# Keys and values of three context groups: projected in the first layer, or during the second attention

## The chip, the cores and the metric

The kernel runs on one core of one Trainium2 chip. The metric is device time in microseconds, from one launch to its end, as the median of several executions. The engines are TensorE (PE, with its weight loads shown apart as PEld), VectorE (DVE), ScalarE (ACT), GpSimd (POOL) and SyncE (SP), which here only issues DMAs. Each has its own instruction stream and runs it in order; they meet at semaphores.

## What is computed

Two layers over `x` (16 sequences of 128 tokens, 256 wide) with a context of the same shape. Cut to what matters here:

```python
x = x + xattn0(layernorm(x), ctx, ctx)      # one head of 256; keys and values: context and own tokens
x = x + moe(layernorm(x))                   # 2 of 16 experts a token, and 2 shared experts
x = x + xattn1(layernorm(x), ctx)           # 16 query heads, 4 key/value heads of 8, rotary positions
x = x + ternary_ffn(layernorm(x))
# xattn1: k = rope(Wk @ ctx + bk); v = Wv @ ctx + bv; softmax(q k / sqrt(8)) v, then Wo
```

The keys and values of `xattn1` depend on the context and on weights alone, so they may be made at any time before they are used.

## The kernel before

The 16 sequences are four groups (`g`, 0 to 3) of four. One list, `PIECES`, names all pieces of work in order; each engine walks it and issues its share of each piece, so the list fixes the order on every engine. It has three parts.

`front()` is the first attention. Group by group: transpose (`xt`), project (`q`, `k`, `v`), scores (`s`), transpose the probabilities (`pt`), `at`, `o`, then layer norm (`rows1`), routing (`xt2`, `route`, `gates`, `rank`, `spot`). Pieces of neighbouring groups are interleaved. Beside them ACT and POOL split the expert weights into two halves (`high`), and POOL sends rows to scratch memory sorted by expert (`scatter`).

`kv1(g)`, also in `front()`, makes keys and values of group `g` for the second attention: on PE 8 matmuls for keys (`wk1`, `wk1r`, 4 each) and 8 for values (`wv1`; an f32 matmul is counted twice in the trace), reading the context tile that the first attention has in SBUF; on DVE two operations on the keys (line 1601) and one on the values (line 1605). `split_keys(g)` is five POOL operations (lines 867 to 875), which split the keys into three bf16 terms, and then a DMA to scratch. In the SP queue the same piece also holds the loads of the context, the store of the normalised rows, and for the last group the row loads of the first experts.

`experts()` runs 40 units: 10 shared ones, 24 pairs of routed blocks, 6 shared ones. Among them are `tails` and `pos`, which finish the sorted positions, and `ct`, `abs`, `wsum`, `quant`.

`attention()` is the second attention with the last feed-forward part between. It has 32 steps `s`, eight to a group. In a step PE makes four pairs of score tiles for the row maxima (`max`, four matmuls each, DVE reduces them at line 1884), and from step 3 on four tiles `st` of transposed scores, which ACT exponentiates (line 1063), and the products with the values (`pv`). `mt` transposes the maxima, `stack` sends them by four small DMAs on ACT's queue (`mlo`, `mhi`) into the query tiles; an `st` of a new pair waits for them. `around(s)` puts side work behind each quarter of a step: `combine` (expert outputs fetched by the gather DMAs of POOL, line 908), `q1` and its split, `keys(g)` (14 DMAs of a group's keys from scratch), gathers.

PSUM banks are handed out in rings by `Ring`, in order of the list. `main`, with seven banks, serves front and experts; in the second attention `max` has banks 0 to 2, `st` banks 3 to 6 (two at a time), `pv` bank 7. A tile waits until the previous owner of its banks is emptied (`room`).

Of the kernel before, what the change touches and what calls it, by code (L numbers as in the profile page):

```python
# [16 lines left out]
P = 128  # L17
# [80 lines left out]


# [16 lines left out]
def front():  # L116
# [31 lines left out]
def experts():  # L148

    among = {0: [("turned",), ("total",)], 1: [("starts",), ("keys", 0)], 2: [("blocks",), ("rowsin",)], 3: [("ct", 1)], 4: [("abs", 0)], 5: [("wsum", 0)], 6: [("ct", 2), ("tails",)],  # L150
             7: [("pos",)], 18: [("raw", 1)], 20: [("abs", 1), ("ct", 3)], 22: [("wsum", 1)], 30: [("raw", 2)]}
# [4 lines left out]
    among[LATE] = [("wsum", 2)]  # L156
    among[LATE + 2] = [("combine", 0), ("combine", 1), ("rows2", 0), ("gather", 1)]
# [13 lines left out]
    p += [("q1", 2), ("q1", 3), ("q1r", 2), ("q1r", 3), ("gather", 2), ("gather", 3)]  # L171
# [3 lines left out]
def around(s):  # L175
# [110 lines left out]
def tiles_of(piece):  # L286
# [14 lines left out]
    if what == "kv1":  # L301
        return [("k1", n, "main", 1, 2), ("v1", n, "main", 1, 1)]
# [75 lines left out]
def build(nc, a):  # L378
    with ExitStack() as ctx:  # L379
# [91 lines left out]
        kr = part(RS, 15360, 768).rearrange("p (a b) -> p a b", a=3)  # L471
        kres = part(RS, 16128, 256)
# [28 lines left out]
        xn4 = part(RW, 12288, 1024).rearrange("p (b k) -> p b k", b=GB)  # L501
        ps = ctx.enter_context(nc.psum_tensor("ps", [P, BANKS, 512], F32))
# [26 lines left out]
        xs_zeroed, scattered = sem("xs_zeroed"), sem("scattered")  # L529
# [57 lines left out]
        def _(sp):  # L587
# [51 lines left out]
            def load_rows(l):  # L639
# [9 lines left out]
                if n == 0:  # L649
                    sp.wait_ge(xs_zeroed, 16)  # L650
# [22 lines left out]
            def at(g):  # L673
# [12 lines left out]
                if g == 1:  # L686
                    sp.wait_ge(zeroed, 4)
                    sp.dma_start(xs.rearrange("(e r) k -> r e k", e=E)[0:P], part(zero, 0, 256, F16).rearrange("p (o k) -> p o k", o=1)
                                 .broadcast_to([P, E, 2 * D])).then_inc(xs_zeroed, 16)

            def split_keys(g):
# [5 lines left out]
                if g + 2 < NG:  # L697
                    sp.wait_ge(*full("v1", g))
# [4 lines left out]
                    .then_inc(xd_stored[g], 16)  # L703
                sp.wait_ge(k_split, g + 1)
# [14 lines left out]
            def keys(g):  # L719
# [4 lines left out]
                elif g:  # L724
                    sp.wait_ge(k_split, NG)
                else:
# [77 lines left out]
            does = dict(at=at, split_keys=split_keys, rowsin=first_routed_rows, raw=load_raw, down=down, evict=evict, keys=keys, q1r=q1, take=take,  # L804
# [8 lines left out]
        def _(pool):  # L813
# [47 lines left out]
            def split_keys(g):  # L861
# [4 lines left out]
                pool.wait_ge(*empty("k1", g))  # L866
                pool.tensor_tensor(kr[:, 2, :], kr[:, 0, :], kr[:, 1, :], ALU.add).then_inc(k_step, 1)
                pool.wait_ge(k_step, 4 * g + 1)
                pool.tensor_copy(terms[:, 0, :], kr[:, 2, :]).then_inc(k_step, 1)
                pool.wait_ge(k_step, 4 * g + 2)  # L870
                pool.tensor_tensor(kres, kr[:, 2, :], terms[:, 0, :], ALU.subtract).then_inc(k_step, 1)
# [1124 lines left out]
```

## Time and profile before

| | us |
|---|---|
| median of 3 runs | 772.76 |
| lowest and highest | 760.11, 774.49 |
| the profiled execution | 759.6 |
| span of its trace, first to last instruction | 756.9 |
| PE busy | 554.0 |
| DVE busy | 469.5 |
| ACT busy | 325.0 |
| POOL busy | 244.2 |

No engine is busy throughout, so the shares of the page don't say what bounds a stretch. The span is read in stretches: the first attention runs to about 169 us, the expert units to about 322 us, the second attention with the last feed-forward part to the end. In a timeline row the bracket is the idle time of that engine ahead of the row and what ended it. Lines of the program that issue through a helper share one line (1126 is every matmul), so tiles are told by their names and shapes.

### The profile page before, as it was taken

How to read it: one execution, taken by the hardware profiler on the slowest of the kernel's cores; microseconds unless marked ns; L12 is line 12 of the kernel's file. 1: busy time of each engine (PE TensorE's matmuls, PEld its weight loads, DVE VectorE, ACT ScalarE, POOL GpSimd, SP SyncE). 2: the span in 40 equal slices, each digit the busy share in tenths (PEclk: the TensorE clock that was granted, in tenths of full speed). 3: DMA queues.
4: the chain of work that ended last, by engine and by line, in shares of the span. 5: the costliest groups of instructions: out<-in, count | busy, mean ns of one | idle time of the engine just before them, and what ended most of it. 6: DMA issues, size and time to landing. Idle time of an engine off the chain costs nothing. (4 is left out here: it accounts for less than half of the span.)

```text
span 756.9 us, 11868 instructions
## 1 busy us (share of the span) xinstructions
PE 554.0 (73%) x4251; PEld 319.4 (42%) x4251; DVE 469.5 (62%) x1061; ACT 325.0 (43%) x486; POOL 244.2 (32%) x292
## 2 busy tenths in 40 slices
PE   2498999858797677732667676588776888766887
PEld 1276777745575565510222232234332352222454
DVE  2478476675478574677857867467686665670442
ACT  1024564324445555100336445154653556465622
POOL 3004676866200001345271424532351220000433
PEclk9799999967889898855578689698898998697999
DMA  9951421542345757143062104611044110101100
GB/s 265 296 165 51 155 68 42 139 140 92 87 102 148 203 140 192 49 78 80 11 126 52 29 25 86 128 16 44 24 74 86 16 45 2 33 7 29 32 29 28
DMA packets 93821, 64.58 MB, mean 85 GB/s; under 512 B 45169, under 2 KB 87811, under 8 KB 92803
## 3 DMA queue, kind: packets, MB, share of 16 engines
q1 hardware_dynamic: 88643, 55.17, 29.6%
q0 software_dynamic: 3072, 8.39, 4.1%
q8 instruction: 34, 0.56, 0.3%
q10 hardware_dynamic: 2048, 0.27, 0.3%
q14 instruction: 24, 0.20, 0.1%
HBM read 31.00 MB, written 20.19 MB: 68 GB/s over the span
## 5 line engine op out<-in xcount | busy, mean ns | idle before, releaser
L1884 DVE TENSOR_REDUCE M<-ps 128x2 f32<-128x512 f32 x256 | 163.4, 682 | 72.9 <-PE ps L1126 72.7
L1063 ACT ACTIVATE RW<-ps 128x1024 f32<-128x1024 f32 x128 | 128.1, 1025 | 139.4 <-PE ps L1126 125.1
L1126 PE MATMUL ps<-RS 128*128 128x128 f16 (+3 forms) x912 | 91.4, 259 | 26.1 <-issue 15.1
L1126 PEld LDWEIGHTS ps<-RS 128*128 128x128 f16 (+1 forms) x912 | 78.2, 125 | 39.7 <-issue 24.0
L1126 PE MATMUL ps<-RW,Vs 128*32 128x256 f32 x1024 | 84.9, 460 | 11.9 <-ACT wqkvo L1075 10.1
L1126 PE MATMUL ps<-RS,RW 48*128 48x256 bf16 (+1 forms) x448 | 58.7, 313 | 18.8 <-DVE M L1884 15.1
L908 POOL DMA_INDIRECT RW<-expert_scratch,pos x32 | 31.2, 976 | 113.7 <-DMA expert_scratch<-RS 104.8
L1126 PE MATMUL ps<-tmp,xrow 48*128 48x256 bf16 x256 | 31.0, 326 | 38.6 <-DVE M L1884 31.5
L941 POOL TENSOR_TENSOR RS<-RS,RW 128x512 f16<-128x512 f32 x32 | 36.7, 1157 | 65.5 <-ACT RW L1111 65.5
L1126 PE MATMUL ps<-RW,RS 50*128 50x512 bf16 (+1 forms) x224 | 45.6, 399 | 15.3 <-DMA RW<-mlo 8.4
L1126 PEld LDWEIGHTS ps<-RS,RW 48*128 48x128 bf16 (+1 forms) x448 | 30.6, 105 | 48.3 <-DVE M L1884 22.6
L1126 PEld LDWEIGHTS ps<-RW,Vs 128*32 128x32 f32 x1024 | 30.3, 124 | 48.5 <-issue 21.5
L1032 ACT ACTIVATE RS<-RS,fac 128x256 f16<-128x256 f32 x40 | 20.3, 508 | 42.9 <-DVE RS L1751 42.6
L1470 DVE BATCH_NORM_STATS2 stats<-acc 128x6 f32<-128x256 f32 x64 | 24.0, 418 | 23.4 <-DMA acc<-in_x 22.6
L925 POOL TENSOR_TENSOR RS<-RS 128x256 f32<-128x256 f32 x16 | 11.6, 748 | 83.0 <-DMA RS<-inv_scratch 83.0
L1126 PE MATMUL ps<-RS,tern_gate 128*128 128x512 f16 x128 | 32.9, 379 | 4.7 <-DVE RS L1931 4.6
L1126 PEld LDWEIGHTS ps<-tmp,xrow 48*128 48x128 bf16 x256 | 9.9, 101 | 62.2 <-DVE M L1884 38.4
L1126 PE MATMUL ps<-RS,tern_up 128*128 128x512 f16 x128 | 33.1, 381 | 4.1 <-DVE RS L1922 4.1
L1126 PE MATMUL ps<-xrow,tmp 50*128 50x512 bf16 x128 | 28.8, 456 | 9.6 <-DMA xrow<-mlo 8.5
L895 POOL DMA_INDIRECT sorted_scratch<-xrow,spot x32 | 32.7, 1022 | 8.8 <-issue 8.8
L887 POOL TENSOR_TENSOR RW<-tmp,RW 128x768 f16<-128x768 f32 x18 | 30.4, 1705 | 8.5 <-ACT RW L1009 8.4
L1931 DVE SCALAR_TENSOR_TENSOR RS<-ps,ffn_c,RS 128x512 f32<-128x512 f32 x32 | 23.2, 742 | 15.5 <-PE ps L1126 12.7
(240 smaller groups left out, 961.2 us busy)
## 6 DMA issues: line engine op xcount, KB each, us to landing
expert_scratch<-RS SPq DMA_DIRECT2D x24, 256.0 KB, 2.8
RW<-in_wg SPq DMA_DIRECT2D x6, 384.0 KB, 6.0
RW<-in_wu SPq DMA_DIRECT2D x6, 384.0 KB, 6.3
RW<-in_w SPq DMA_DIRECT2D x3, 768.0 KB, 7.3
q_scratch<-RS SPq DMA_DIRECT2D x12, 192.0 KB, 2.7
acc<-in_x SPq DMA_DIRECT2D x4, 512.0 KB, 7.9
RS<-in_ctxT SPq DMA_DIRECT2D x8, 256.0 KB, 4.6
RS<-in_ctx SPq DMA_DIRECT2D x4, 512.0 KB, 5.6
```

Source lines behind the costliest of these rows:

```text
L887: pool.tensor_tensor(W_parts[:, experts, m, 1, :], scaled[:, h, :, :], W_parts[:, experts, m, 0, :], ALU.subtract)\
L895: pool.indirect_dma_start(xs, bass.IndirectOffsetOnAxis(spot[:, n:n + 1], 0), rows[:, t, :], None)\
L908: pool.indirect_dma_start(yk[:, t % GB, k, :], None, ys, bass.IndirectOffsetOnAxis(pos[:, 2 * t + k:2 * t + k + 1], 0))\
L925: pool.tensor_tensor(num[:, j, :], num[:, j, :], den[:, j, :], ALU.mult).then_inc(normed, 1)
L941: pool.tensor_tensor(hlo[:, e, :], h_sb[:, e % 2, :], hhi[:, e, :], ALU.subtract).then_inc(h_lo, 1)
L1032: act.activation(yhi[:, i % 2, :], y_sb[:, i % 2, :], ACT.Copy, scale=fac[:, 4:5]).then_inc(y_hi, 1)
L1063: act.activation(PT[:, k, :, :].rearrange("p i k -> p (i k)"), tile("st", n, 2), ACT.Exp, scale=float(HD) ** -0.5)\
L1126: return pe.matmul(out, lhsT, rhs, start=first, stop=last)
L1470: dve.bn_stats(stats[n % 2][:, t, :], acc[:, t, :]).then_inc(ln_stats[n % 2], 1)
L1884: dve.tensor_reduce(M[:, 2 * p + kv // 2, at:at + 2], tile("smax", 2 * n + i).rearrange("p (a b) -> p a b", a=2), AX.X, ALU.max).then_inc( ...
L1931: dve.scalar_tensor_tensor(out=h_sb[:, e % 2, :], in0=tile("gate4", n), scalar=ffn_c[:, 1:2], in1=s_sb[:, e % 2, :], op0=ALU.mult, op1=ALU ...
```

## The change

`kv1` and `split_keys` of groups 1, 2 and 3 leave `front()` and go into the second attention: group 1 to step 1, group 2 to step 6, group 3 to step 7, each behind the first quarter of the step (`split_keys` behind the second). Group 0 stays. The context tiles are overwritten by then, so 512 KB for each of the three groups is loaded again (`ctx2`): groups 1 and 2 in unit 35 of the experts, group 3 behind the last unit. The new tile `kv15` holds keys and values in two banks of the ring `st`, with one signal for both; its temporaries have places of their own. `keys(1)` moves from step 3 to step 4. What the SP piece held beside the keys is now `rowsout`. In `experts()`, `tails` moves from unit 6 to 5 and `pos` from 7 to 6. Two semaphores are shared with others.

```diff
+KEY_STEPS = {1: 1, 6: 2, 7: 3}
...
         if g + 1 < NG:
-            later += [("rows1", g), ("kv1", g), ("split_keys", g)] + ranked
+            later += [("rows1", g)] + ([] if g else [("kv1", g), ("split_keys", g)]) + [("rowsout", g)] + ranked
         else:
-            later += [("kv1", g)] + ranked + [("ahead", n) for n in range(AHEAD)] + [("rows1", g), ("split_keys", g)]
+            later += ranked + [("ahead", n) for n in range(AHEAD)] + [("rows1", g), ("rowsout", g)]
...
+    among[LATE + 1] = [("ctx2", 1), ("ctx2", 2)]
...
-    p += [("q1", 2), ("q1", 3), ("q1r", 2), ("q1r", 3), ("gather", 2), ("gather", 3)]
+    p += [("q1", 2), ("q1", 3), ("q1r", 2), ("q1r", 3), ("gather", 2), ("gather", 3), ("ctx2", 3)]
...
+    if s in KEY_STEPS:
+        side[0] += [("kv1", KEY_STEPS[s])]
+        side[1] += [("split_keys", KEY_STEPS[s])]
...
+        if o == (3 if g else 4):
+            side[0] += [("keys", g + 1)]
         if o == 3:
-            side[0] += [("keys", g + 1)]
             side[1] += [("q1", t)]
...
-        return [("k1", n, "main", 1, 2), ("v1", n, "main", 1, 1)]
+        return [("kv15", n, "st", 2, 3)] if n else [("k1", n, "main", 1, 2), ("v1", n, "main", 1, 1)]
...
+            def load_ctx_again(g):
+
+                if g == NG - 1:
+                    sp.wait_ge(*full("down5", len(UNITS) - 1))
+                else:
+                    sp.wait_ge(w_copied, 2 * PAIRS)
+                sp.dma_start(ctx2[g], a["ctx"][GB * g:GB * g + GB].rearrange("b s d -> s b d")).then_inc(ctx2_in[g][0], 16)
...
-                elif g:
-                    sp.wait_ge(k_split, NG)
-                else:
+                elif g == 0:
                     sp.wait_ge(w_low, 2 * CHUNKS)
...
-                if t == 0 and kb == 0:
-                    pe.wait_ge(*empty("v1", NG - 1))
+                if r == 0 and kb == 0:
+                    pe.wait_ge(*empty("kv15" if g else "v1", g))
```

On PE in the first attention, behind the scores of group 2 (`ps<-RS 128x256`), stood before:

```order
L1126 MATMUL ps<-wqkvo,RS 128x256 x8
L1126 MATMUL ps<-RS 128x256 x8
L1126 MATMUL ps<-RS,wk 32x256 x4
L1126 MATMUL ps<-RS,wk1r 32x256 x4
L1126 MATMUL ps<-wv,RS 128x32 x8
L1126 MATMUL ps<-cnt,below 128x16
```

and stands now:

```order
L1152 MATMUL ps<-wqkvo,RS 128x256 x8
L1152 MATMUL ps<-RS 128x256 x8
L1152 MATMUL ps<-cnt,below 128x16
```

The three rows of `kv1(1)` are gone, and the ranks (`cnt`) follow the scores at once; the same holds for the other two groups.

On PE in steps 6 and 7 of the second attention stood before (`tmp,xrow` and `RS,RW` are the pairs `max`, `xrow,tmp` the tiles `st`, `RW,Vs` the products `pv`, `ident,M` is `mt`):

```order
L1126 MATMUL ps<-tmp,xrow 128x256 x4
L1126 MATMUL ps<-RW,Vs 32x256 x8
L1126 MATMUL ps<-xrow,tmp 128x512 x2
L1387 MATMUL ps<-ident,M 32x128
L1126 MATMUL ps<-tmp,xrow 128x256 x4
```

and stands now:

```order
L1152 MATMUL ps<-tmp,xrow 128x256 x4
L1152 MATMUL ps<-RW,Vs 32x256 x8
L1152 MATMUL ps<-xrow,tmp 128x512 x2
L1152 MATMUL ps<-RW,wk 32x256 x4
L1152 MATMUL ps<-RW,wk1r 32x256 x4
L1152 MATMUL ps<-wv,RW 128x32 x8
L1419 MATMUL ps<-ident,M 32x128
L1152 MATMUL ps<-tmp,xrow 128x256 x4
```

`kv1(2)` stands ahead of `mt` and of the next pair `max`; one step later `kv1(3)` stands in the same way ahead of a `max`.

In the SP queue, behind the last expert stores, stands now (`RW<-in_ctx` are the new loads, `RS<-k_scratch` is `keys(1)`, `xrow<-RS` the first queries, `q_scratch` the queries of group 1):

```order
L740 DMA expert_scratch<-RS 128x2x256 x3
L725 DMA RW<-in_ctx 128x4x256 x2
L778 DMA xrow<-RS 8x16x256 x24
L725 DMA RW<-in_ctx 128x4x256
L729 DMA k_scratch<-ksplit 128x3x256
L781 DMA q_scratch<-RS 128x3x256
L755 DMA RS<-ones 2x16x128
L759 DMA RS<-k_scratch 8x2x1024 x6
L755 DMA RS<-ones 2x16x128
L759 DMA RS<-k_scratch 8x2x1024 x6
L781 DMA q_scratch<-RS 128x3x256
L793 DMA RW<-q_scratch 24x4096
```

Before, `keys(1)` came straight behind the `xrow<-RS` rows, ahead of both query stores; it now stands between them.

## Rows read from the trace of the kernel before

**Rows 1.** The page, parts 1 and 2: busy time, and 40 equal slices.

```profile
PE 554.0 (73%) x4251; PEld 319.4 (42%) x4251; DVE 469.5 (62%) x1061; ACT 325.0 (43%) x486; POOL 244.2 (32%) x292
PEclk9799999967889898855578689698898998697999
```

**Rows 2.** Busy time by stretch: from:to length, engines (count), PEclk, DMA share, GB/s.

```profile
78.00:135.00 57.00, 55.26 (x355) 43.61 (x353) 35.27 (x113) 31.44 (x56) 38.35 (x34) 1.00 0.27 92
137.40:143.00 5.60, 5.53 (x35) 5.56 (x36) 0.53 (x1) 0.65 (x2) 5.27 (x5) 0.70 0.13 38
331.00:347.00 16.00, 3.94 (x25) 0.96 (x24) 10.76 (x20) 0.00 (x0) 10.21 (x13) 0.50 0.53 94
391.00:401.50 10.50, 9.41 (x65) 2.75 (x61) 6.26 (x11) 5.56 (x7) 7.21 (x8) 0.51 0.94 159
401.50:412.00 10.50, 7.01 (x90) 2.85 (x91) 8.38 (x15) 6.91 (x9) 0.00 (x0) 1.00 0.11 38
```

**Rows 3.** Timeline of the first attention, PE: start, us, what, count, [idle <-releaser].

```profile
95.63 0.64 PE L1126 MATMUL ps<-RS,wk 128*32 128x256 f32 x8
96.63 1.97 PE L1126 MATMUL ps<-wv,RS 128*128 128x32 f32 x16
...
98.69 1.07 PE L1138 MATMUL ps<-ident,RS 128*128 128x128 f32 x8
...
104.45 1.09 PE L1191 MATMUL ps<-ident,RS 128*128 128x128 f32 x8 [1.23 <-DVE RS L1601]
105.61 3.70 PE L1126 MATMUL ps<-RS,wqkvo 128*128 128x512 f32 x8
...
110.02 3.74 PE L1126 MATMUL ps<-RS 128*128 128x128 f32 x32
...
137.47 5.44 PE L1126 MATMUL ps<-RS 128*128 128x128 f32 x32 [2.39 <-DVE RS L1520]
```

**Rows 4.** The same stretch on ACT, the copy of `xt` of group 3.

```profile
104.48 1.07 ACT L958 ACTIVATE RS<-ps 128x512 f32<-128x512 f32 x2
```

**Rows 5.** The same stretch on DVE.

```profile
133.07 0.86 DVE L1601 SCALAR_TENSOR_TENSOR RS<-ps,bk,rope 128x256 f32<-128x256 f32 x2
133.86 0.41 DVE L1605 TENSOR_TENSOR Vs<-ps,bv 128x256 f32<-128x256 f32 x1
...
156.22 1.38 DVE L1483 TENSOR_SCALAR RS<-acc,mv,rstd 128x256 f32<-128x256 f32 x4 [0.40 <-POOL rstd L835]
```

**Rows 6.** Timeline of the expert units, PE: the products for `wsum` and `tails`.

```profile
196.08 0.38 PE L1126 MATMUL ps<-wsum,ones_f 128*128 128x1 f32 x2 [0.69 <-DVE RS L1751]
...
200.74 0.38 PE L1126 MATMUL ps<-ends,ones 16*128 16x32 f32 x2 [1.85 <-DVE ends L1710]
```

**Rows 7.** Timeline of step 1 of the second attention, PE and DVE.

```profile
339.97 0.61 PE L1126 MATMUL ps<-tmp,xrow 48*128 48x256 bf16 x4 [0.84 <-DVE M L1884]
...
345.88 1.01 DVE L1849 SCALAR_TENSOR_TENSOR acc<-RW,topw,acc 128x256 f32<-128x256 f32 x2 [4.01 <-DMA RW<-expert_scratch,pos]
```

**Rows 8.** Timeline of steps 3 to 7, PE.

```profile
372.53 1.22 PE L1126 MATMUL ps<-RS,wq 128*128 128x256 f32 x2
...
378.91 0.70 PE L1126 MATMUL ps<-RS,wq 128*128 128x256 f32 x2
...
390.77 0.61 PE L1126 MATMUL ps<-xrow,tmp 50*128 50x512 bf16 x2 [4.77 <-DMA xrow<-mlo]
...
407.18 0.39 PE L1126 MATMUL ps<-xrow,tmp 50*128 50x512 bf16 x2 [1.05 <-DMA xrow<-mlo]
407.41 0.38 PE L1126 MATMUL ps<-tmp,xrow 48*128 48x256 bf16 x4
...
408.66 0.39 PE L1126 MATMUL ps<-tmp,xrow 48*128 48x256 bf16 x4 [0.66 <-DVE M L1884]
```

**Rows 9.** Step 9 of the second attention: a `combine` on DVE, and POOL beside it.

```profile
429.79 1.89 DVE L1849 SCALAR_TENSOR_TENSOR acc<-RW,topw,acc 128x256 f32<-128x256 f32 x2
...
429.81 1.59 POOL L925 TENSOR_TENSOR RS<-RS 128x256 f32<-128x256 f32 x2
```

More of the change, by code:

```diff
@@ L148, in experts @@
 def experts():
-    among = {0: [("turned",), ("total",)], 1: [("starts",), ("keys", 0)], 2: [("blocks",), ("rowsin",)], 3: [("ct", 1)], 4: [("abs", 0)], 5: [("wsum", 0)], 6: [("ct", 2), ("tails",)],
-             7: [("pos",)], 18: [("raw", 1)], 20: [("abs", 1), ("ct", 3)], 22: [("wsum", 1)], 30: [("raw", 2)]}
+    among = {0: [("turned",), ("total",)], 1: [("starts",), ("keys", 0)], 2: [("blocks",), ("rowsin",)], 3: [("ct", 1)], 4: [("abs", 0)], 5: [("tails",), ("wsum", 0)], 6: [("ct", 2), ("pos",)],
+             18: [("raw", 1)], 20: [("abs", 1), ("ct", 3)], 22: [("wsum", 1)], 30: [("raw", 2)]}
     for k in range(QUARTERS):
@@ L501, in build @@
         xn4 = part(RW, 12288, 1024).rearrange("p (b k) -> p b k", b=GB)
+        ctx2 = {g: part(RW, 10240 + 1024 * (g - 1), 1024).rearrange("p (b k) -> p b k", b=GB) for g in range(1, NG)}
+        kr.append(part(RS, 14848, 512).rearrange("p (a b) -> p a b", a=2))
+        k_rot.append(part(RW, 13312, 256))
+        kres.append(part(RW, 13568, 256))
         ps = ctx.enter_context(nc.psum_tensor("ps", [P, BANKS, 512], F32))
@@ L697, in split_keys @@
                 if g + 2 < NG:
-                    sp.wait_ge(*full("v1", g))
+                    if g == 0:
+                        sp.wait_ge(*full("v1", 0))
                     sp.wait_ge(*full("at", 2 * g + 1))
@@ L802, in down4 @@
                 sp.dma_start(a["out"][GB * g:GB * g + GB].rearrange("b s d -> s b d"), acc[:, GB * g:GB * g + GB, :]).then_inc(stored, 16)
-            does = dict(at=at, split_keys=split_keys, rowsin=first_routed_rows, raw=load_raw, down=down, evict=evict, keys=keys, q1r=q1, take=take,
+            does = dict(at=at, rowsout=rows_out, ctx2=load_ctx_again, split_keys=split_keys, rowsin=first_routed_rows, raw=load_raw, down=down, evict=evict, keys=keys, q1r=q1, take=take,
                         inv=inverses, down4s=down4)
@@ L865, in split_keys @@
                 terms = ksplit[:, g % 2, :, :]
[L866 to L867 removed]
+                parts, turned, rest = (x[min(g, 1)] for x in (kr, k_rot, kres))
+                if g:
+                    pool.wait_ge(*empty("kv15", g, 2))
+                else:
+                    pool.wait_ge(*empty("k1", g))
+                pool.tensor_tensor(turned, parts[:, 0, :], parts[:, 1, :], ALU.add).then_inc(k_step, 1)
                 pool.wait_ge(k_step, 4 * g + 1)
[L869 removed]
+                pool.tensor_copy(terms[:, 0, :], turned).then_inc(k_step, 1)
                 pool.wait_ge(k_step, 4 * g + 2)
[L871 removed]
+                pool.tensor_tensor(rest, turned, terms[:, 0, :], ALU.subtract).then_inc(k_step, 1)
                 pool.wait_ge(k_step, 4 * g + 3)
[L873 removed]
+                pool.tensor_copy(terms[:, 1, :], rest).then_inc(k_step, 1)
                 pool.wait_ge(k_step, 4 * g + 4)
[L875 removed]
+                pool.tensor_tensor(terms[:, 2, :], rest, terms[:, 1, :], ALU.subtract).then_inc(k_split, 1)
             def scales():
@@ L1220, in kv1 @@
                     pe.wait_ge(w_small, 16 * 11)
-                room("k1", g)
+                    room("k1", 0)
+                    rows, k1, v1 = ctx_sb[0], tile("k1", 0), tile("v1", 0)
+                else:
+                    pe.wait_ge(*ctx2_in[g])
+                    room("kv15", g)
+                    rows, k1, v1 = ctx2[g], tile("kv15", g, 2), tile("kv15", g, 2)[:, 2 * T:]
                 for r, w in enumerate((wk1, wk1r)):
                     for j in range(GB):
-                        i = mm(tile("k1", g)[32 * j:32 * j + 32, r * T:(r + 1) * T], w[:], ctx_sb[g % 2][:, j, :])
-                done(i, "k1")
-                room("v1", g)
+                        i = mm(k1[32 * j:32 * j + 32, r * T:(r + 1) * T], w[:], rows[:, j, :])
+                if g == 0:
+                    done(i, "k1")
+                    room("v1", 0)
                 for j in range(GB):
@@ L1229, in kv1 @@
                         n = 2 * j + kb
-                        i = mm(tile("v1", g)[:, 32 * n:32 * n + 32], ctx_sb[g % 2][:, j, kb * P:(kb + 1) * P], wv1[:])
-                done(i, "v1")
+                        i = mm(v1[:, 32 * n:32 * n + 32], rows[:, j, kb * P:(kb + 1) * P], wv1[:])
+                done(i, "kv15" if g else "v1")
             def xt2(g):
```

38 lines of the change are left out of this document (20 added, 18 removed).

## The prediction

> **What bounds the kernel now.** The page comes first. PE leads with 554.0 us, 73% of the span, and no engine is near 100% [rows 1], so a total decides nothing: `kv1` moves from one stretch to another, and its price is that of the engine waited for last in each. The second view is the busy time by stretch. From 78 to 135 us PE is busy 55.26 of 57.00 us at full clock [rows 2], and the first reading would be that all PE time taken out there is won. The third view, the timeline, corrects that, because a busy PE is not always the one that ends the wait.
>
> In group 1 `kv1` lies on PE from 95.63 to 98.60 us, 2.97 us, of which the eight value matmuls take 1.97 [rows 3]. But the next long piece, `q(3)`, starts at 105.61, and it reads what ACT copied from 104.48 to 105.55 [rows 4]. ACT reaches that copy behind its own chain: layer norm of group 1 on DVE, the row copy, four operations on expert weights. Nothing in that chain waits for `kv1(1)`. In group 2 `at(3)` waits 2.39 us for DVE's copy of the transposed probabilities [rows 3], and the `kv1` operations of DVE, 0.86 and 0.41 us, stand ahead of that copy [rows 5]. In group 3 DVE's `kv1` is over when the next operation still waits 0.40 us for POOL's reciprocal root [rows 5].
>
> In the second attention the reader is to see a chain without slack that hands from PE to DVE and back: at full clock PE waits 0.66 us for DVE's reduction before every second `max`, and DVE waits for the next pair in its turn [rows 8]. Between steps it waits for the small DMAs that carry the maxima: 4.77 us at 390.77, 1.05 us at 407.18 [rows 8].
>
> **The front, group by group.** Group 1: without `kv1(1)` the ranks and `xt(3)` go ahead some 1 us earlier (they wait for the normalised rows of group 3, ready at about 97.6), `v` and `pt` end near 102.7, and PE waits there for ACT. Before, the wait ahead of `pt` was 1.23 us [rows 3]; it becomes some 2.9 ahead of `q(3)`. Saved: 0.1 us at most. The clock may take some back. Behind an idle time of 2.39 us the granted clock in the next stretch was 0.70, a mix of the levels of 2.4 and 1.2 GHz [rows 2], and `at(3)` took 5.44 us where `at(2)` took 3.74 [rows 3], 1.7 more. I put half of that on `q(3)`: +0.9.
>
> Group 2: DVE is 0.86 + 0.41 = 1.27 us sooner at the copy that `at(3)` waits for: -1.3. PE's idle time ahead of `at(3)` grows from 2.39 by about 2 us, since PE loses 2.97 and DVE 1.27 only. I add 0.5 for the clock (0 to 1.7). Group 3: 0, the cover is POOL's root (0.40 us left of it). If that cover were gone, 1.3 us would be won, to be seen as an earlier `xt2`.
>
> The Trainium skill says the same of the clock, and it speaks against this change: by "TensorE: Matmul & The Clock Gate", section "HAM oscillation — how this bites in real kernels", an array left idle between bursts of matmuls falls to half rate and starts the next burst slow. The trace agrees at `at(3)`. By the page both new idle times would be paid in full, which is a rival below.
>
> POOL loses five operations a group. Their follower is the weight split, which goes at the pace of ACT, so 0. The SP queue loses its waits for the keys; the loads behind them were early already: 0.
>
> `tails` one unit earlier: PE waits 0.69 us for `wsum` and, one unit on, 1.85 us for `tails` [rows 6]. Both waits now stand in one unit, one behind the other, and overlap: between 0 and 1.9 us won, I take -1.0. `pos` does the same work one unit earlier: 0.
>
> Front and experts together: +0.9 - 1.3 + 0.5 - 1.0 = -0.9 us.
>
> **The loads.** Groups 1 and 2 are read from about 295 us on, some 45 us ahead of use; group 3 is issued behind the first queries at about 342 us, and is needed some 65 us later. They cost nothing as waits. In the way they can be only of the gathers; DVE waits for one until 345.88 [rows 7], and that wait is covered below by a longer one.
>
> **Step 1.** PE is free at 339.97 + 0.61 = 340.58 us [rows 7], at a granted clock of 0.50 [rows 2]. The price of half clock is taken from `q1`: 1.22 against 0.70 us, a factor of 1.74 [rows 8]. 2.97 x 1.74 = 5.2 us, so the keys are there at 345.8; DVE adds 1.27 and reaches `combine` at 347.05 instead of 345.88 [rows 7]: +1.2. With a full doubling it is 1.9. I take +1.5. Behind `kv1(1)` PE has the next `max`, whose reduction comes behind `combine` on DVE anyway.
>
> POOL's five key operations now run beside `combine`. One `combine` took 1.89 us for two operations while POOL ran a multiplication of two SBUF tensors [rows 9], against 1.01 [rows 7]: up to +0.9 in the upper bound, 0 in the sum, as the pair that is hit may be a reduction. The "GPSIMD Engine Reference" of the Trainium skill, section "1. Specifications", says that POOL and VectorE share SBUF interfaces, and names VectorE operations with two SBUF inputs as those that meet; `combine` is one, and the trace agrees.
>
> **Step 6.** `kv1(2)` starts where `mt` now starts, near 400 us, at half clock; the full clock comes at 401.5 (0.51 in the stretch before, 1.00 behind [rows 2]). 1.5 us at half clock do 0.86 of the 2.97, the remaining 2.1 run at full: 3.6 us. Then PE's next four matmuls (0.39 us [rows 8]) run while DVE does its 1.27 [rows 5], so the next reduction starts 0.9 us late: +4.5. All at full clock it is 3.9, all at half 6.1.
>
> **Step 7.** `kv1(3)` stands behind the `st` at 407.18, at full clock: 2.97 + 0.9 = +3.9 (half clock: 6.1). I see no wait for anything outside this chain that would take these up: the stores and gathers for the next group are ready many microseconds before step 8.
>
> Queues passed: `keys(1)`, 14 DMAs, now stands between the query stores of group 1 in the SP queue. It delays the second store by little, since that waits for POOL's split. The maxima's DMAs, for which PE waits 4.77 us, may meet less or more traffic: 0, bounds -4.8 and +4.8 (the wait gone, or doubled). `split_keys(3)` stands in the SP queue ahead of the loads of the first sums; POOL should be done as ACT copies the sums: 0.
>
> **The sum.** Attention 1.5 + 4.5 + 3.9 = 9.9; the rest -0.9; together +9.0 us. Against the profiled execution of 759.6 us (span 756.9) that is 768.6. The three runs shown lie at 760.11, 772.76 and 774.49 us; the profiled one is like the lowest. On the median: 772.76 + 9.0 = 781.8 us, +1.2%.
>
> **Rivals.**
> - *The front gives PE's time back.* If PE and not ACT sets the pace of the front, each group returns 2.97 us and group 1 its wait of 1.23: 10.1, and 1.0 for `tails`. 9.9 - 11.1 = -1.2, faster than before: 771.6. For it speaks 55.26 of 57.00 us busy [rows 2]; against it ACT's copy [rows 4]. It decides once the front and the experts return over 9.9 us. 0.15.
> - *The clock.* Step 6 and 7 at half clock (6.1 each), step 1 1.5, POOL's 0.9; in the front 1.7 on both `q(3)` and `at(3)`, less 2.3: 14.6 + 1.1 = +15.7, 788.5 us. For it: half clock follows idle time twice above. Against: `kv1` itself keeps PE busy. 0.2.
> - *The maxima's DMAs.* The wait of 4.77 goes, as the query loads that load the engines (DMA share 0.94 [rows 2]) come later than `mlo`: 9.0 - 4.8 = +4.2, 777.0 us. Or `keys(1)` lengthens it by as much: 786.6. 0.15 together.
> - *The forecast*, 781.8: 0.5; its own range is 778 to 786.
>
> **Numbers.** Low end: below the first rival's 771.6, because a median may fall toward the lower of the shown runs, 13 us down, in part: 766. High end: the clock rival and some of that spread: 792. About 2% is what a measurement of this kernel can tell from no change, here 15.5 us. The forecast, the first and the third rival lie within; the clock rival lies at the edge, and I count most of it as slower and add something for the spread: slower 0.23, same 0.73, faster 0.04, which needs the first and the third rival at once.
>
> **What would show it.** Right: `q(3)` starts at 105 to 106 us as before, now with an idle time of 2 to 3 us ahead of it on PE ended by ACT; `at(3)` about 1 us earlier; the second attention starts 0 to 3 us earlier; `combine` of step 1 waits for nothing of the gathers, and starts 1 to 2 us later against the step's start; from the wait at 390.77 to step 8 the chain is longer by about 8 us. Wrong: expert units that start 5 us or more earlier; steps 6 and 7 each longer by under 2 us; a wait for `mlo` in step 5 that is gone or doubled; new waits on `kv15` or on the new loads.

## The result, and the profile after

| kernel | median | runs | profiled execution | its span | mean granted clock |
|---|---|---|---|---|---|
| before | 767.75 us | 4 (760.11 to 774.49) | 759.6 us | 756.9 us | 0.860 |
| changed | 776.06 us | 4 (771.33 to 778.47) | 778.18 us | 776.4 us | 0.846 |

The medians differ by 8.3 us, the two profiled executions by 19.5 us of span. The ratio is 1.0183, with a 95% interval of 1.0133 to 1.0233, so about 14 us (10 to 18); it is taken from fast runs alone, and two of the four runs of the kernel before (772.76 and 774.49 us) lie more than 1.5% above its fastest and count as slow. So the change is slower; whether by more or less than 2% is not decided. In later comparisons the median of the kernel before was 766.9 to 767.5 us over 25 to 29 runs, and 762.1 over 11. The profiled execution of the kernel before (759.6 us) is its shortest of the four, that of the changed kernel (778.18) lies above its median, so differences of the two traces overstate the loss. The page of the changed kernel, parts 1 and 2, answers to [rows 1]:

```profile
PE 570.2 (73%) x4251; PEld 328.0 (42%) x4251; DVE 470.3 (61%) x1061; ACT 325.3 (42%) x486; POOL 243.8 (31%) x292
PEclk9799999768999897755765779699998999677989
```

The counts are the same, DVE, ACT and POOL have the same busy time within 1 us, and PE has 16.2 us more. PE did the same number of matmuls and took longer for them. The table says where, for these two executions: the start of a step is the start of its first reduction of maxima on DVE (eight a step, L1884 before, L1918 after), and each column is the difference of two starts.

| stretch | before | changed | difference | forecast |
|---|---|---|---|---|
| span start to step 0 | 334.77 | 333.70 | -1.07 | -0.9 |
| step 0 | 5.82 | 5.82 | 0.00 | 0 |
| step 1 | 14.97 | 16.67 | +1.70 | +1.5 |
| steps 2 to 4 | 29.45 | 29.43 | -0.02 | 0 |
| step 5 | 12.59 | 10.90 | -1.69 | 0 |
| step 6 | 7.36 | 13.92 | +6.56 | +4.5 |
| step 7 | 6.92 | 15.48 | +8.56 | +3.9 |
| steps 8 to 30 | 259.15 | 259.42 | +0.27 | 0 |
| step 31 to the end | 85.89 | 91.08 | +5.19 | 0 |

Busy time by stretch of the changed kernel; the first five answer to [rows 2]:

```profile
78.00:135.00 57.00, 49.72 (x291) 39.65 (x289) 35.33 (x111) 32.00 (x57) 35.80 (x29) 1.00 0.33 109
137.40:143.00 5.60, 5.60 (x34) 5.60 (x33) 0.00 (x0) 1.10 (x2) 4.52 (x5) 0.60 0.20 70
331.00:347.00 16.00, 9.02 (x56) 5.02 (x56) 10.96 (x19) 0.00 (x0) 10.22 (x13) 0.56 0.69 113
391.00:401.50 10.50, 9.47 (x71) 3.45 (x71) 4.91 (x8) 4.93 (x6) 7.72 (x8) 0.51 0.94 151
401.50:412.00 10.50, 8.15 (x68) 3.52 (x67) 6.73 (x13) 3.43 (x4) 2.85 (x5) 0.65 0.21 67
404.70:425.20 20.50, 17.20 (x116) 7.62 (x116) 9.34 (x17) 5.53 (x7) 5.08 (x10) 0.50 0.07 21
```

In the front PE lost 5.5 us of work between 78 and 135 us and the stretch became no shorter. From 404.7 to 425.2 us PE is busy 17.20 of 20.50 us at a clock of 0.50, that is at 1.2 GHz throughout. In the kernel before a stretch of the same length there ran at 2.4 GHz:

```profile
401.30:421.80 20.50, 12.77 (x161) 5.09 (x161) 16.95 (x30) 12.32 (x14) 0.00 (x0) 1.00 0.19 40
```

Timeline of PE in the first attention and the experts, changed kernel, for [rows 3] and [rows 6]:

```profile
105.49 3.70 PE L1152 MATMUL ps<-RS,wqkvo 128*128 128x512 f32 x8 [2.85 <-ACT RS L984]
...
109.90 3.74 PE L1152 MATMUL ps<-RS 128*128 128x128 f32 x32
...
135.71 6.75 PE L1152 MATMUL ps<-RS 128*128 128x128 f32 x32 [4.31 <-DVE RS L1552]
...
198.67 0.38 PE L1152 MATMUL ps<-ends,ones 16*128 16x32 f32 x2 [2.37 <-DVE ends L1744]
198.97 0.38 PE L1152 MATMUL ps<-wsum,ones_f 128*128 128x1 f32 x2
...
207.36 1.50 PE L1152 MATMUL ps<-RS 128*128 128x128 f16 x24
```

`q(3)` (the first row) starts at 105.49 where it started at 105.61, now behind a wait of 2.85 us for ACT's copy. `at(3)` starts 1.76 us earlier, takes 6.75 us against 5.44, and keeps 0.45 of them. The gain of the whole stretch is smaller than that of its parts: `expert_row` in the first expert units comes 0.91 us later than before (186.05 against 185.14), unit 10 (the last row) 2.19 earlier (207.36 against 209.55), step 0 only 1.07 earlier.

Timeline of the second attention of the changed kernel, steps 6 and 7, PE, for [rows 8]. The products for keys are the two rows with `wk` and `wk1r`, those for values the row with `wv`:

```profile
398.85 1.08 PE L1152 MATMUL ps<-RW,wk 128*32 128x256 f32 x8
399.70 1.08 PE L1152 MATMUL ps<-RW,wk1r 128*32 128x256 f32 x8
400.71 2.24 PE L1152 MATMUL ps<-wv,RW 128*128 128x32 f32 x16
402.78 0.27 PE L1419 MATMUL ps<-ident,M 128*32 128x128 f32 x1
...
405.50 0.61 PE L1152 MATMUL ps<-tmp,xrow 48*128 48x256 bf16 x4 [1.91 <-DVE M L1918]
406.04 1.93 PE L1152 MATMUL ps<-RW,Vs 128*32 128x256 f32 x16
...
413.11 0.61 PE L1152 MATMUL ps<-xrow,tmp 50*128 50x512 bf16 x2 [0.82 <-DMA xrow<-mlo]
413.65 1.08 PE L1152 MATMUL ps<-RW,wk 128*32 128x256 f32 x8
414.50 1.08 PE L1152 MATMUL ps<-RW,wk1r 128*32 128x256 f32 x8
415.51 3.62 PE L1152 MATMUL ps<-wv,RW 128*128 128x32 f32 x16
419.07 0.61 PE L1152 MATMUL ps<-tmp,xrow 48*128 48x256 bf16 x4
```

The reader is to see three things. The addition of step 6 takes 3.93 us of PE (398.85 to 402.78), where 3.6 was forecast; the clock rises within it, at 401.3. Behind it PE waits 1.91 us for DVE. And from then on every product is a slow one: 0.61 for what took 0.39 in [rows 8], 1.93 for `pv` (1.07 at full clock), and 3.62 us for the values of group 3, which take 1.97 at full clock [rows 3]. On DVE the wait for group 3's keys is plain:

```profile
419.25 0.88 DVE L1635 SCALAR_TENSOR_TENSOR RS<-ps,bk,rope 128x256 f32<-128x256 f32 x2 [7.52 <-PE ps L1152]
```

### The profile page after: what moved, and what is told of

Read it like the earlier page. It is cut to its first block and busy times, and to the rows that moved or that the text cites. A ratio compares the mean times of both kernels' runs of the same rounds, so it can differ in the third digit from the quotient of the medians.

```text
span 776.4 us, 11872 instructions
## 1 busy us (share of the span) xinstructions
PE 570.2 (73%) x4251; PEld 328.0 (42%) x4251; DVE 470.3 (61%) x1061; ACT 325.3 (42%) x486; POOL 243.8 (31%) x292
## 5 line engine op out<-in xcount | busy, mean ns | idle before, releaser
L1918 DVE TENSOR_REDUCE M<-ps 128x2 f32<-128x512 f32 x256 | 163.3, 681 | 73.3 <-PE ps L1152 73.0
L1152 PE MATMUL ps<-RW,Vs 128*32 128x256 f32 x1024 | 87.5, 472 | 10.4 <-ACT wqkvo L1101 9.2
L1152 PE MATMUL ps<-RW,RS 50*128 50x512 bf16 (+1 forms) x224 | 43.9, 387 | 13.4 <-DMA RW<-mlo 9.1
L1152 PE MATMUL ps<-RS,tern_up 128*128 128x512 f16 x128 | 34.7, 396 | 4.1 <-DVE RS L1956 4.1
```

What stands on the lines that cost most here:

```text
L1152: return pe.matmul(out, lhsT, rhs, start=first, stop=last)
L1918: dve.tensor_reduce(M[:, 2 * p + kv // 2, at:at + 2], tile("smax", 2 * n + i).rearrange("p (a b) -> p a b", a=2), AX.X, ALU.max).then_inc( ...
```

## The experiments

The question is what makes steps 6 and 7 cost 15.1 us instead of 8.4. A product is called wide here when it streams 256 columns into 32 output partitions, as those of the keys do, and narrow when it streams 32 columns into 128, as those of the values do. Candidates: the half clock, and then what brings it on (the narrow value products, DVE's operations and the wait of 1.91 us, or the other addition); the operations themselves; or something outside them. Twelve kernels were run. Columns as in the table above, as changes against the trace before; "0 to 10" is the whole length from step 0 to step 10. The medians of a line stand against that of the kernel before in the same comparison. Each kernel has one trace, and outside the additions traces differ too: steps 8 to 30 come out between 6.9 us shorter and 4.2 us longer than in the trace before.

| kernel | 0 and 1 | 4 and 5 | 6 and 7 | 0 to 10 | median | before | ratio (95%) |
|---|---|---|---|---|---|---|---|
| changed | +1.7 | -1.7 | +15.1 | +15.2 | 776.1 | 767.8 | 1.0183 (1.013 to 1.023) |
| e1 no additions | +0.1 | +0.3 | +1.3 | +1.9 | 759.9 | 767.5 | 0.988 (0.978 to 0.998) |
| e5 group 2 only | -0.1 | +0.9 | +7.8 | +8.3 | 768.2 | 767.5 | 1.000 (0.995 to 1.005) |
| e4 group 3 only | +0.9 | 0.0 | +8.2 | +9.8 | 765.9 | 767.5 | 0.998 (0.994 to 1.003) |
| e7 wide values | +1.0 | -0.5 | +5.1 | +5.2 | 765.0 | 767.0 | 1.004 (1.000 to 1.009) |
| e8 DVE's part small | +1.2 | -1.2 | +14.5 | +15.8 | 775.0 | 767.0 | 1.012 (1.007 to 1.016) |
| e10 few narrow ones | +1.1 | -0.6 | +9.1 | +9.7 | 765.9 | 766.9 | 1.000 (0.997 to 1.004) |
| e13 wide ones added | +6.0 | -0.3 | +19.2 | +25.3 | 784.3 | 762.1 | 1.031 (1.027 to 1.036) |
| e3 groups 2, 3 ahead of waits | +1.7 | -0.3 | +3.1 | +6.4 | 766.5 | 767.5 | 0.998 (0.994 to 1.002) |
| e9 all ahead of waits | +1.5 | -0.5 | +3.5 | +4.1 | 770.1 | 767.0 | (4 runs) |
| e11 values apart | +1.0 | -0.5 | +7.0 | +8.9 | 770.0 | 766.9 | 1.005 (1.002 to 1.008) |
| e12 three waits | +1.7 | -0.5 | +3.5 | +6.3 | 771.1 | 766.9 | 1.005 (1.002 to 1.008) |
| e2 tails only | -0.1 | +0.2 | 0.0 | +0.2 | 764.1 | 767.0 | 0.997 (0.992 to 1.001) |

**Is it the additions at all? (e1)** Group 0's keys are read for all groups, and the second loads are gone too.

```diff
-KEY_STEPS = {1: 1, 6: 2, 7: 3}
+KEYS_AT = {}
-    among[LATE + 1] = [("ctx2", 1), ("ctx2", 2)]
```

> The changed kernel without the work it puts into the second attention: the key and value products, the key splits and the second context readings of groups 1 to 3 are left out (their attention reads group 0's keys, their values stay at 1). What is left of the change is the lighter front and the earlier tails. Theory A (the loss is all in steps 1, 6 and 7 of the second attention): step 0's first maxima at 333.7 us as in the changed kernel (334.8 before), no step loses anything against the kernel before, and the time is 1 to 3 us under the kernel before, 14 to 17 us under the changed kernel. Rival B (some of the 14 us comes from things around the additions, the later load of the keys of group 1 or another clock from the front on): the time is above the kernel before by 2 us or more.

Measured: 759.86 us, 16.2 under the changed kernel, and 1.9 us lost from step 0 to 10 against the trace before. A holds on the place of the loss (it had put this kernel 1 to 3 us under the kernel before; it is 7.7 under). The second loads and the key splits went with the additions here; e7 below keeps both, and its steps 6 and 7 cost 5.1 us, so they can't make the 15.1. The later `keys(1)` stayed and is excluded. Step 0 began at 336.94, not at 333.7: eleven of the traces with the new front, and the changed kernel's, have it between 332.5 and 340.0, so that a gain of 1 us there can't be read from two traces. The 1.5 us in step 6, where nothing is added, go with the clock: it rose at 408.1 instead of 401.3.

**One addition alone (e5, e4).** The table, now by step and quarter, holds one group, and the other groups read group 0's keys:

```diff
-KEY_STEPS = {1: 1, 6: 2, 7: 3}
+KEYS_AT = {(6, 0): 2}    e5
+KEYS_AT = {(7, 0): 3}    e4
```

> Like the kernel without the additions, but with group 2's keys and values as in the changed kernel, at step 6 (groups 1 and 3 left out). Theory A (an addition costs its own work and, through TensorE falling to half clock at 404.7 us instead of 421.8, the same again in the matmuls around and behind it): steps 6 and 7 together come 7 to 10 us later than without additions, with step 7 losing 1 to 4 us though nothing was added to it. Rival B (only its own work counts, at the 4.5 us of the forecast for this step): 4 to 5 us in step 6, and step 7 loses nothing. Rival C (the 6.6 us measured for step 6 is all there is): 6 to 7 us in step 6 and nothing in step 7.

> Like the kernel without the additions, but with group 3's keys and values as in the changed kernel, at step 7 (groups 1 and 2 left out). Theory A (the 8.6 us of step 7 is its work at half clock plus step 7's own matmuls at half clock, and the half clock came from the addition of step 6): with nothing in step 6 the clock is full when step 7's products come, and step 7 costs 3.5 to 5.5 us. Rival B (8.6 us is the price of these operations wherever the clock stands, set by the chain from TensorE to VectorE to the next maxima): 7.5 to 9 us again.

Group 2 alone: step 6 +6.3, and step 7, to which nothing is added, +1.5, with PE at half clock from 411.1 to 424.8 us. Against the trace before, the 7.8 us are theory A at its lower edge; against e1, the kernel that the expectation names, it is 4.8 + 1.7 = 6.5, between A and the others, so this run doesn't decide. Group 3 alone: +8.2, not 3.5 to 5.5. So my account that step 7 is dear because step 6's addition had pulled the clock down falls; each addition pays about as much alone. The execution traced here is with 771.5 us one of the two longest of its kernel, but the medians agree that one addition is dear: e5 lies 8.3 us above e1, e4 6.1. The clock fell at 408.2 us, just ahead of its products (the `st` in front takes 0.54, between 0.39 and 0.61):

```profile
408.08 0.54 PE L1157 MATMUL ps<-xrow,tmp 50*128 50x512 bf16 x2 [1.04 <-DMA xrow<-mlo]
408.55 1.08 PE L1157 MATMUL ps<-RW,wk 128*32 128x256 f32 x8
...
410.41 3.62 PE L1157 MATMUL ps<-wv,RW 128*128 128x32 f32 x16
```

**PE's part or DVE's? (e7, e8)** e7 gives the values the keys' form, e8 cuts DVE's two operations on the keys to 16 of 256 columns.

```diff
                 for j in range(GB):
+                    if g:
+                        i = mm(v1[32 * j:32 * j + 32, 0:T], wv1[:], rows[:, j, :])
+                        continue
```

```diff
-   out=kr[min(g, 1)][:, r, :], in0=k1[:, r * T:(r + 1) * T]
+   out=kr[min(g, 1)][:, r, 0:16], in0=k1[:, r * T:r * T + 16]
```

> The changed kernel with the sixteen narrow value matmuls (128x32, 1.97 us in all at full clock and 3.62 us at half) of each of groups 1 to 3 replaced by eight wide ones with the shape of the keys' (about 0.64 and 1.08 us), so that their values are wrong and TensorE has 1.3 to 2.5 us less to do at each place; VectorE has the same to do. Theory A (it is TensorE's own work that is under-priced, the narrow matmuls above all): each of steps 1, 6 and 7 costs 1.3 to 2.5 us less, and where the clock then stays full from 401.3 us on, step 7 costs 3 to 4 us less; in all 5 to 8 us less than the changed kernel. Rival B (the price is VectorE's 2.2 us behind the values and TensorE's wait for it): the idle stretch of 1.9 us behind the addition is still there and under 3 us are won in all.

> The changed kernel with the two turning operations of VectorE on the keys of groups 1 to 3 (0.88 us each) cut to 16 of their 256 columns, so that the keys of these groups are not computed right; TensorE's work is whole. It takes about 1.5 us of VectorE's 2.2 us away at each place. Theory A (TensorE's narrow matmuls make the price): steps 6 and 7 cost at most 1.5 us less each. Rival B (VectorE's operations, which stand between TensorE's products and the next maxima, empty TensorE for 1.9 us, and with that wait its clock falls to half at 404.7 us): the wait behind the addition of step 6 shrinks to about 0.4 us, the clock stays full to about 421 us as before the change, and 6 to 10 us are won in all.

e7: steps 6 and 7 cost 2.7 and 2.4 us, 5.1 instead of 15.1, and the median is 11 us lower. PE lost 4.5 us of work there (from the start of the row with `wv` to the next row it is 2.07 + 3.56 us in the changed kernel, 0.54 + 0.55 in e7). The other 5.5 us of the 10.0 won go with the clock, which is full for 27.3 us. That is more than the 5 to 8 us that theory A foresaw.

```profile
402.10:429.40 27.30, 16.91 (x220) 6.73 (x212) 20.32 (x39) 13.23 (x16) 5.72 (x11) 1.00 0.22 48
```

The wait for DVE is still there, unchanged in length, and no fall follows it:

```profile
402.51 0.60 PE L1152 MATMUL ps<-RW,wv 128*32 128x256 f32 x8
...
405.71 0.40 PE L1152 MATMUL ps<-tmp,xrow 48*128 48x256 bf16 x4 [1.84 <-DVE M L1921]
406.04 1.07 PE L1152 MATMUL ps<-RW,Vs 128*32 128x256 f32 x16
```

e8: the wait shrinks to 1.40 us, and steps 6 and 7 still cost 14.5, at a clock of 0.55 from 401.3 to 425 us. But its expectation took 0.88 us for one operation, and it is both together, so that only 0.50 us was taken away and not 1.5 (changed kernel, then e8):

```profile
403.06 0.88 DVE L1635 SCALAR_TENSOR_TENSOR RS<-ps,bk,rope 128x256 f32<-128x256 f32 x2 [5.25 <-PE ps L1152]
402.28 0.38 DVE L1636 SCALAR_TENSOR_TENSOR RS<-ps,bk,rope 128x16 f32<-128x16 f32 x2 [5.18 <-PE ps L1152]
```

So e8 alone is a weak test of B: a wait of 0.4 us never came about. e7 is the stronger one: with DVE's whole part and a wait of 1.84 us the clock stays full, so this wait is not enough to bring it down. Whether it has a share together with the narrow products is not shown.

**Without the narrow ones (e10).** Is it their absence, or the wide ones in their place, that keeps the clock?

```diff
+                        if g and n:
+                            continue
```

> The changed kernel with seven of the eight value products of each of groups 1 to 3 left out (one narrow product of the eight stays), so that most of their values are not computed. TensorE has 1.7 us (full clock) to 3.2 us (half) less to do at each place than in the changed kernel, and about the same as or less than with wide matmuls in their place. Theory A (the narrow matmuls take long and, while they run, TensorE does too little for its clock to stay up; without them step 6 costs 2.7 us and step 7 2.4 us, as it did with wide ones): steps 6 and 7 together cost 4 to 6 us instead of 15.1. Rival B (it was the wide matmuls put in their place that kept the clock full from 402 to 429 us; with fewer matmuls of any kind the clock falls all the same): steps 6 and 7 together cost 8 to 11 us, and TensorE is at half clock again from about 404.7 us.

Measured: 9.1 us, and half clock from 405.1 us with one short rise. B holds on the price and on the fall. Leaving out seven of eight narrow products saves 6.0 us, near the 4.9 us that they took (7/8 of 2.07 + 3.56), but doesn't keep the clock, though PE has less to do than in e7:

```profile
405.10:408.50 3.40, 3.27 (x28) 1.20 (x28) 1.87 (x3) 0.21 (x1) 1.70 (x3) 0.50 0.22 67
408.50:411.90 3.40, 1.76 (x24) 0.56 (x20) 2.54 (x4) 2.32 (x3) 0.00 (x0) 1.00 0.05 11
411.90:425.60 13.70, 12.11 (x83) 3.93 (x83) 7.08 (x14) 5.50 (x6) 2.85 (x5) 0.50 0.06 19
```

**More wide ones (e13).** Everything is computed, and a wide product that nobody reads stands ahead of each narrow one.

```diff
+                        if g:
+                            mm(v1[32 * j:32 * j + 32, T:2 * T], wv1[:], rows[:, j, :])
                         i = mm(v1[:, 32 * n:32 * n + 32], rows[:, j, kb * P:(kb + 1) * P], wv1[:])
```

> The changed kernel, all of it computed, with one more wide product (the shape of the keys', its result read by nobody) ahead of each of the eight narrow value products of groups 1 to 3. This adds work to TensorE at each place: eight wide ones, by the rows of the keys' four (0.64 us at full clock, 1.08 at half) 1.3 us at full clock and 2.2 us at half. Theory A (more work but of the wide kind keeps the clock up, as wide products in the place of the narrow ones did): TensorE is at full clock for most of 402 to 425 us, steps 6 and 7 together cost 9 to 12 us instead of 15.1, and the time is 3 to 6 us under the changed kernel although more is done. Rival B (the wide ones kept the clock only because the narrow ones were gone; narrow ones lower it whatever stands beside them): the clock falls at 405 us again, steps 6 and 7 together cost 17 to 20 us, and the time is 2 to 6 us above the changed kernel.

```profile
402.26 0.64 PE L1152 MATMUL ps<-RW,wk 128*32 128x256 f32 x8
402.72 0.61 PE L1152 MATMUL ps<-RW,wk1r 128*32 128x256 f32 x8
403.15 0.59 PE L1152 MATMUL ps<-RW,wv 128*32 128x256 f32 x2
403.68 0.41 PE L1152 MATMUL ps<-wv,RW 128*128 128x32 f32 x2
404.02 0.62 PE L1152 MATMUL ps<-RW,wv 128*32 128x256 f32 x2
```

```profile
400.00:413.60 13.60, 11.21 (x91) 5.29 (x93) 5.48 (x12) 3.83 (x5) 5.09 (x8) 1.00 0.54 84
413.60:420.40 6.80, 6.36 (x55) 1.93 (x50) 3.53 (x6) 3.30 (x4) 0.89 (x2) 0.50 0.12 34
420.40:430.70 10.30, 8.78 (x62) 4.29 (x58) 2.59 (x6) 1.28 (x2) 1.43 (x3) 1.00 0.00 1
```

The clock did what A says: full through both additions but for the first 0.9 us of the second. The price did what B says, +19.2 us, and the median is 8.3 us above the changed kernel's, more than either theory had, because I had sized the added products wrongly. Four keys' products, one for each quarter of the output partitions, start 0.46 us before the next four (402.26 to 402.72), while a wide one and a narrow one in turn take 0.87 us a pair. Eight pairs are 7.0 us, against 1.97 for the eight narrow ones alone: 5.0 us added at each place, not 1.3. Taken off, 19.2 - 10.0 = 9.2 us are left for steps 6 and 7. So narrow products are there in full number and the clock stays up; they are not what brings it down by themselves.

**Ahead of the waits (e3, e9, e11, e12).** The full computation, with the places of the additions changed:

```diff
-KEY_STEPS = {1: 1, 6: 2, 7: 3}
+KEYS_AT = {(1, 0): 1, (4, 3): 2, (8, 3): 3}     e3
+KEYS_AT = {(0, 3): 1, (4, 3): 2, (13, 3): 3}    e9
+KEYS_AT = {(1, 0): 1, (4, 3): 2, (13, 3): 3}    e12
+KEYS_AT = {(1, 0): 1, (6, 0): 2, (7, 0): 3}     e11
+VALUES_AT = {(0, 3): 1, (4, 3): 2, (13, 3): 3}  e11
```

> The changed kernel, all of it computed, with group 2's products moved from the head of step 6 to the last quarter of step 4, ahead of the 4.8 us wait for the first low maxima of a group that opens step 5 (its split at step 5), and group 3's from the head of step 7 to the last quarter of step 8 (its split at step 9), ahead of the 2.6 us wait of that place. Theory A (TensorE's waits for low maxima are idle time that an addition can fill): group 2's addition costs 0 to 3 us, group 3's 3 to 6 us, together 8 to 12 us less than in the changed kernel. Rival B (the wait is behind the same VectorE work that the addition delays, so it moves with it): less than 4 us are won, whatever the clock does.

> All of the computation, with each of the three additions put ahead of a wait for a group's or step's low maxima that the trace of the kernel before shows: group 1's in the last quarter of step 0 (a wait of 5.95 us follows at 342.0 us), group 2's in the last quarter of step 4 (4.77 us at 386.0 us), group 3's in the last quarter of step 13 (6.49 us at 469.4 us). Theory A (these waits do not move with the addition, as group 2's 4.3 us in step 4 came back whole in step 5): steps 0, 4 and 13 each lose 3 to 5 us and the step behind each wins it back, so that the profiled span is level with the kernel without the additions, 1 to 3 us under the kernel before. Rival B (only the wait of step 5 does so, since VectorE is free in it): group 1 or group 3 costs 3 us or more net, and the time is that of the kernel before or above it.

> All of the computation; the narrow value products become pieces of their own, apart from the keys': the keys' products stay where the changed kernel has them (steps 1, 6 and 7), the values' go ahead of three waits for low maxima (last quarters of steps 0, 4 and 13). Theory A (the narrow products cost the clock when they stand in steps 6 and 7, and are hidden ahead of a wait): steps 6 and 7 cost 2 to 3 us each, the values 0 to 1.5 us each, and the time is 8 to 12 us under the changed kernel, within 3 us of the kernel before. Rival B (the clock falls in steps 6 and 7 for another reason, as it did in step 7 of the kernel with all three additions ahead of waits): steps 6 and 7 together still cost 8 us or more.

> All of the computation; group 1's keys and values at step 1 as in the changed kernel, group 2's ahead of the wait that opens step 5 and group 3's ahead of the wait in step 14. Theory A: group 1 costs 1.7 us, group 2 -0.5 to +0.5 us, group 3 1.5 us net, plus what the clock does between 400 and 430 us with nothing added there (between 0 and 4 us, as the earlier runs show), so 764 to 769 us, level with the kernel before. Rival B (a version ahead of waits beats the kernel before, by the 1 to 2 us that the front and the earlier tails give): under 763 us.

e3: group 2 costs 4.27 us in step 4 and step 5 gives 4.59 back, of which the changed kernel, with nothing added in step 4, had 1.69 as well; the wait for the low maxima there is 1.38 us instead of 3.50 in the changed kernel, and the values take 1.97 us:

```profile
385.43 0.64 PE L1157 MATMUL ps<-RW,wk 128*32 128x256 f32 x8
385.88 0.61 PE L1157 MATMUL ps<-RW,wk1r 128*32 128x256 f32 x8
386.43 1.97 PE L1157 MATMUL ps<-wv,RW 128*128 128x32 f32 x16
...
391.11 0.39 PE L1157 MATMUL ps<-xrow,tmp 50*128 50x512 bf16 x2 [1.38 <-DMA xrow<-mlo]
```

The median is 9.6 us under the changed kernel, in the 8 to 12 of A, though by other parts: group 3 costs 3.31 - 1.46 = 1.85 us net in steps 8 and 9, less than the 3 to 6 of A, while step 7 costs what nobody foresaw. It lengthens by 3.5 to 4.4 us in e3, e9 and e12, where it holds no addition. There the wait for the low maxima, 1.05 us in [rows 8], is 3.52 us in e3, 2.61 in e9, 2.44 in e12, and PE goes on at half clock. The DMA queue of SP in e12 shows what came late (L785 stores the queries, L797 loads them):

```profile
388.47 8.30 SPq L785 DMA_DIRECT2D q_scratch<-RS  x2
396.83 2.84 SPq L797 DMA_DIRECT2D RW<-q_scratch  x6
```

In the changed kernel the loads are issued from 391.57 us. The addition at the end of step 4 delays the query products behind it, so the query traffic moves 5 us towards step 7's maxima. I read this from the order in time; no run took it apart.

Group 1 ahead of its wait (e9) costs 5.2 - 3.7 = 1.5 us net, no better than 1.7 at step 1; group 3 in step 13 costs 5.0 - 3.5 = 1.5 in e9 and 3.9 - 1.9 = 2.0 in e12. With step 7's loss the medians of e9 and e12 are 770.1 and 771.1 us, and both expectations of theory A missed on the high side. e9's rival B has the time right but not the reason, as no group costs 3 us net; e12's rival B (under 763 us) is wrong. In e11 the keys' products cost 2.4 us in step 6, as A had it, but 4.7 in step 7, where PE waits 2.32 us for the low maxima and is at half clock again from 414.4 us; its median of 770.0 is 6 us under the changed kernel, not 8 to 12. Neither theory fits it whole.

**The tails (e2).**

```diff
-... 5: [("wsum", 0)], 6: [("ct", 2), ("tails",)],
-    7: [("pos",)], 18: ...
+... 5: [("tails",), ("wsum", 0)], 6: [("ct", 2), ("pos",)],
+    18: ...
```

> The kernel before with only the move of the tails (and of the positions behind them) one unit earlier among the experts; keys and values stay in the first layer. Theory A (the wait of 1.85 us for the tails at 200.7 us was the one that this removes): unit 10's first matmul comes 1.0 to 2.3 us earlier, and the time is 1 to 2 us less. Rival B (the wait goes to the next piece, or the tails come too late at the new place): within 0.5 us of the kernel before at unit 10.

From the product with `expert_row` to unit 10's run of `x24` (207.36 above) it is 21.3 us in the changed kernel and 21.8 in e2, where the kernel before takes 24.4. The sum of the two waits of [rows 6], 2.54 us, is nearly whole again as one of 2.37. What went is a third wait, which stood a unit later in the kernel before:

```profile
208.32 1.44 PE L1126 MATMUL ps<-RW,RS 128*128 128x256 f16 x6 [2.51 <-DVE RS L1721]
```

L1721 is the first operation of `pos`. So A has the place right; the gain at unit 10, 2.6 us, is above its 1.0 to 2.3, and the wait that went is another one. Of the kernels run, this one has the lowest median with the full computation, 764.1 us, but its interval holds 1; none is shown to beat the kernel before. e2 also lasts 90.8 us from step 31 to the end, against 85.89 before: those 5 us of the changed kernel come without any addition. Of the fourteen traces four last 85.9 to 86.0 us there (the kernel before, e7, e11, e13), the others 88.0 to 91.1; what sets the length is open.

## Why the prediction was right or wrong

The range held: 776.06 us, forecast 781.8 on a median of 772.76 that is 767.75 with a fourth run. "Within 2%" holds for the ratio itself, 1.0183, but its interval reaches 1.0233. The change was put at +9.0 us; measured are 8.3 by the medians and 14 (10 to 18) by the ratio, nearer to the clock rival's +15.7. That the medians come so near is in good part luck: the additions were undersized, and something else gave more than was forecast. By medians e1, without the additions, is 7.7 us under the kernel before (0.9 foreseen) and the changed kernel 16.2 above e1 (9.9 foreseen); the errors cancel. In the traces steps 6 and 7 alone cost 15.1 us, where 8.4 were forecast. By its steps:

- **Front, PE's time.** Right: `q(3)` is set by ACT, its wait is 2.85 us (2.9 foreseen). The added 0.9 for its clock was not paid: it took 3.70 us as before.
- **Front, `at(3)`.** It starts 1.76 us earlier, where 1.3 was forecast; the clock's 0.5 was 1.3, within its bounds of 0 to 1.7. The page "TensorE: Matmul & The Clock Gate" of the Trainium skill, section "HAM oscillation — how this bites in real kernels", was weighed there; of the two new idle times of 2.85 and 4.31 us only the second was followed by a slower piece.
- **Tails.** -1.0 was too small, -2.6 to -3.1 in the traces: `pos` "the same work one unit earlier: 0" overlooked the wait of 2.51 us on it. That step 0 is nonetheless 1.07 us early, near the 0.9 forecast, is luck: `expert_row` was 0.91 us late instead of 0.1 late, and 1.1 us were lost again between unit 10 and step 0.
- **Step 1.** +1.5, measured +1.70. Right by its size, and `combine` waits for nothing of the gathers.
- **Step 5.** 0, measured -1.69, within the bounds given; the wait for the low maxima was 3.50 instead of 4.77 us.
- **Step 6, +4.5: the first term that failed.** PE's part was near (3.93 us against 3.6). PE's next four matmuls took their 0.39 us, and the four behind them 0.38; then PE waited 1.91 us, and behind that wait all products of the step ran at half clock. +6.56, above the upper bound of 6.1, which priced only the addition at half clock and not the step around it.
- **Step 7, +3.9 "at full clock": the second.** 5.4 us of PE (413.65 to 419.07) plus the step's own matmuls at half clock, +8.56. "`kv1` itself keeps PE busy" was the argument against the clock rival, and it is the sentence that was wrong as a reason: PE was busy 17.20 of 20.50 us, and the clock stayed down.
- **The front's return in medians** stays open: e1 lies 7.7 us under the kernel before, with an interval from 1 to 17, while the traces of e1 and the changed kernel start step 0 2.2 us later and 1.1 earlier than before.

At full clock the sizes would have been about right: e7's 5.1 us plus what narrow products take more than wide ones, twice 1.97 - 0.6, are 7.8 for steps 6 and 7, where 8.4 was forecast; e13's remainder gives 9.2. So of 15.1 us 6 to 7 are put down to half clock by this difference. The 5.5 us of e7 agree, with 1.7 us more by which the narrow products themselves were slower than at full clock (2.07 + 3.56 - 2 x 1.97). How much of this the additions cause is less firm: with nothing added there, step 6 was 1.5 us longer in e1, step 7 1.5 in e5 and 3.5 to 4.4 in e3, e9 and e12, but steps 6 and 7 were unchanged in e2. That half clock is the larger error of the forecast is shown; what brings it on is not.

## What to carry to other kernels

Where PE hands work to DVE and back without slack, price an insertion twice, at full and at half clock, and price the matmuls around and behind it too; here a busy PE was no reason to count on the full one. Put it ahead of a wait for a DMA that doesn't depend on it: of group 2's 4.3 us in e3, 4.6 came back in step 5 against the trace before, 2.9 against the changed kernel. Then check what stood behind the new place (here the query products), as their transfers move towards the next wait.

## What the runs showed that was not expected

- Four wide products that go to different quarters of the output partitions take 0.46 us together, one between narrow ones some 0.6 us. The Trainium skill has this under "TensorEngine Tiling (Array Packing)", section "Key Properties": different tiles can run their weight loads and matmuls in parallel. The rows of e13 agree. Whether the wide one between narrow ones also pays for the change of form is not taken apart by any run.
- A narrow product of the values took 0.25 us at full clock (1.97 for eight) and 0.45 at half (3.62). With an output of half the size it costs twice what a keys' product does in its group of four.
- Being busy is not enough for the clock: 17.20 of 20.50 us busy at 0.50 in the changed kernel, 16.91 of 27.30 us busy at 1.00 in e7. Between these two the form of the values' matmuls differs. But with seven of eight narrow ones left out and nothing in their place (e10) the clock was low as well, and with all of them there and wide ones between (e13) it was full, so that what decides it stays open.
